# A four-layer kernel on eight cores: one semaphore at each stage border in place of block ends and barriers

## The edit

All blocks become parts of one straight stream for each engine. A thin object `Core` takes the place of `nc` and passes each stage's functions straight to the engines. At a border each engine drains, raises one new semaphore, and waits until it stands at five. The semaphores of a stage are no longer cleared at its end: GpSimd clears them in front of the next border. The last stage keeps one all-engine barrier.

```diff
+class Core:
+    ENGINES = 5
+    def __init__(self, nc):
+        self.nc = nc
...
+        self.borders, self.ended, self.last, self.passed = 0, [], [], []
+
+    def sync(self, f):
+        f(self.nc.sync)
...
+    def border(self):
+        self.borders += 1
+        arrived = self.nc.alloc_semaphore(f"arrived{self.borders}")
+        self.nc.clear_and_free_semaphores([*self.ended, *self.passed])
+        for eng in (self.nc.sync, self.nc.tensor, self.nc.scalar, self.nc.vector, self.nc.gpsimd):
+            eng.drain().then_inc(arrived, 1)
+            wait_apart(eng, arrived, self.ENGINES)
+        self.ended, self.passed, self.last = [], self.last, [arrived]
+
+    @contextmanager
+    def engines(self, last=False):
+        yield self
+        if last:
+            self.nc.all_engine_barrier()
+        else:
+            self.border()
+
+    def end(self):
+        self.nc.clear_and_free_semaphores([*self.passed, *self.last, *self.ended])
...
 @contextmanager
 def stage(nc, name):
...
         yield sb, ps, sem
-        nc.clear_and_free_semaphores(sems)
-        nc.all_engine_barrier()
+        nc.ended += sems
...
-        with nc.Block() as block:                 # in ten stages
+        with nc.engines() as block:
...
-        with nc.Block() as block:                 # in finish_attention, stages o2 and o3
+        with nc.engines(last=out is not None) as block:
...
-def program(nc, io):
+def program(bass_core, io):
+    nc = Core(bass_core)
...
+        nc.ended.append(written)
+    nc.end()
```

More of the change, by code:

```diff
@@ L43, with tensor, scalar, vector @@
 CLOCK_STEPS, CLOCK_TAIL, CLOCK_SCAN, CLOCK_FIRST = 8, 16, 16, 24
+class Core:
+    ENGINES = 5
+    def __init__(self, nc):
+        self.nc = nc
+        self.sbuf_tensor, self.psum_tensor, self.dram_tensor = nc.sbuf_tensor, nc.psum_tensor, nc.dram_tensor
+        self.alloc_semaphore = nc.alloc_semaphore
+        self.borders, self.ended, self.last, self.passed = 0, [], [], []
+    def sync(self, f):
+        f(self.nc.sync)
+    def tensor(self, f):
+        f(self.nc.tensor)
+    def scalar(self, f):
+        f(self.nc.scalar)
+    def vector(self, f):
+        f(self.nc.vector)
+    def gpsimd(self, f):
+        f(self.nc.gpsimd)
+    def border(self):
[15 more added lines that the diff above has]
+        self.nc.clear_and_free_semaphores([*self.passed, *self.last, *self.ended])
 @contextmanager
@@ L359, in wait_inputs @@
                 front.wait_emptied(eng, ("in", h, c))
-        with nc.Block() as block:
+        with nc.engines() as block:
             @block.sync
```

## What the kernel has to compute

```python
x = L0_attn_resid                       # (4, 1024, 128), float32
xn = _layernorm(x, axis=-1)
s = _L0_attn_ref(xn, ...)               # recurrent scan over 1024 tokens, 256 channels x 16 states
g = _silu(_L0_ffn_ref(xn, ...))         # 16 experts, 4 chosen, and a shared one
x = x + s * g
xn = _layernorm(x, axis=-1)
s = _L1_attn_ref(xn, ...)               # causal linear attention, 16 heads
g = _silu(_L1_ffn_ref(xn, ...))         # 160 experts, 8 chosen, and a shared one
x = x + s * g
xn = _layernorm(x, axis=-1)
s = _L2_attn_ref(xn, ...)               # softmax attention, 16 heads of 8
g = _silu(_L2_ffn_ref(xn, ...))         # 16 experts, 4 chosen
x = x + s * g
xn = _layernorm(x, axis=-1)
s = _L3_attn_ref(xn, ...)               # causal softmax attention with rotary positions
g = _silu(_L3_ffn_ref(xn, ...))         # 8 experts, 2 chosen, and a shared one
x = x + s * g
return x
```

## Baseline

| what | value |
|---|---|
| time, median of 3 runs | 1203.48 us (1200.35 to 1227.97) |
| span of the profiled execution, slowest core (4) | 1183.6 us |
| spans of the eight cores | 1172.8 to 1183.6 us |
| mean granted TensorE clock, by core | 0.925 to 0.940 |
| PE busy | 1030.1 us (87%) |
| DVE busy | 700.6 us (59%) |
| ACT busy | 520.9 us (44%) |
| POOL busy | 284.4 us (24%) |
| instructions | 12642 |

### Its profile

One profiled execution on the slowest core, in us unless ns is written; L12 is line 12 of the kernel. 1 busy time (PEld: TensorE's weight loads), 2 busy tenths in 40 slices (PEclk: granted clock), 3 DMA queues, 4 the chain that ended last, 5 costly groups with the idle time before them and its releaser, 6 DMA issues. The chain is left out here.

```text
span 1183.6 us, 12642 instructions; the slowest of 8 cores (1172.8 to 1183.6 us)
## 1 busy us (share of the span) xinstructions
PE 1030.1 (87%) x4002; PEld 411.9 (35%) x4002; DVE 700.6 (59%) x1203; ACT 520.9 (44%) x895; POOL 284.4 (24%) x421
## 2 busy tenths in 40 slices
PE   7687888888999999999995797999999576899994
PEld 4232222454343444344453221222222142344431
DVE  3778999586343334333335774777785174777723
ACT  5365666513334333433334353566665541144551
POOL 1245676320000000000000622223232010544421
PEclk9887999998998999999997966999998886999997
DMA  5301000212500000000006273000000046700000
GB/s 124 74 0 29 0 1 0 68 59 72 181 1 0 1 1 0 1 1 0 1 1 144 49 147 81 6 5 4 8 5 8 8 143 164 226 1 6 6 6 16
DMA packets 21298, 48.65 MB, mean 41 GB/s; under 512 B 8521, under 2 KB 11402, under 8 KB 19074
## 3 DMA queue, kind: packets, MB, share of 16 engines
q1 hardware_dynamic: 19480, 47.02, 15.7%
q10 hardware_dynamic: 216, 0.66, 0.3%
q0 software_dynamic: 1536, 0.16, 0.1%
HBM read 42.93 MB, written 3.16 MB: 39 GB/s over the span
## 5 line engine op out<-in xcount | busy, mean ns | idle before, releaser
L2535 ACT ACTIVATE a_prob<-a_score 128x512 f32<-128x512 f32 (+3 forms) x384 | 184.7, 547 | 127.4 <-PE a_score L2490 88.5
L1376 DVE TENSOR_TENSOR f_hid<-f_pw,f_sg 128x512 f32<-128x512 f32 x160 | 107.1, 689 | 199.6 <-PE f_pw L1224 100.7
L2580 DVE TENSOR_REDUCE a_mx<-a_ring 128x1 f32<-128x512 f32 x288 | 187.2, 684 | 51.6 <-PE a_ring L2473 50.0
L1317 ACT ACTIVATE f_sg<-f_pg 128x512 f32<-128x512 f32 x162 | 96.2, 597 | 191.4 <-PE f_pg L1264 191.4
L2473 PE MATMUL a_ring<-e_kst,e_qst 72*128 72x512 bf16 x352 | 136.7, 402 | 17.5 <-DMA e_qst<-scratch3q 5.3
L2490 PE MATMUL a_score<-e_qst,e_kst 75*128 75x512 bf16 (+3 forms) x384 | 137.9, 375 | 12.2 <-DMA e_qst<-a_mrow 7.8
L1264 PE MATMUL f_pg<-xn,f_late 128*128 128x512 f32 x216 | 112.3, 602 | 2.9 <-ACT f_sg L1317 2.9
L1233 PE MATMUL f_acc<-f_hid,f_late 128*128 128x512 f32 x216 | 114.2, 612 | 0.0
L1951 POOL MEMSET vst<- 128x2048 f32 x2 | 3.6, 1804 | 417.8 <-POOLq L64 417.8
L2507 PE MATMUL a_acc<-a_prob,vst 128*32 128x512 f32 (+3 forms) x768 | 98.1, 585 | 0.1
L2473 PEld LDWEIGHTS a_ring<-e_kst,e_qst 72*128 72x128 bf16 x352 | 35.3, 101 | 130.7 <-DVE a_mx L2580 62.3
(11 more groups left out here) (371 smaller groups left out, 1455.7 us busy)
## 6 DMA issues: line engine op xcount, KB each, us to landing
e_w<-in_e_w SPq DMA_DIRECT2D x10, 768.0 KB, 18.8
f_late<-in_e_w SPq DMA_DIRECT2D x6, 1152.0 KB, 16.2
wide<-table SPq DMA_DIRECT2D x24, 256.0 KB, 11.3
e_early<-in_e_w SPq DMA_DIRECT2D x3, 1152.0 KB, 10.9
wide<-table SPq DMA_DIRECT2D x16, 128.0 KB
e_qst<-scratch2q SPq DMA_DIRECT2D x9, 192.0 KB
e_kst<-scratch2k SPq DMA_DIRECT2D x27, 64.0 KB
e_kst<-scratch3k SPq DMA_DIRECT2D x27, 64.0 KB
```

Of the source, the lines that this page charges most:

```text
L1317: act.activation(sg[:, k % BUF, :], pg[:, k % 2, :], ACT.Silu).then_inc(sg_ready, 1)
L1376: dve.tensor_tensor(hid[:, k % BUF, :], pw[:, r % QUAD, :], sg[:, k % BUF, :], ALU.mult).then_inc(hid_ready, 1)
L2535: act.activation(prob[:, g % 2, hh, lows[g]:CH], score[:, n % NSC, 0:CH - lows[g]], ACT.Exp, scale=scale).then_inc(prob_ready, 1)
L2580: dve.tensor_reduce(mx[:, hh, qt, half:half + 1], slot[:, 0:k1 - k0], AX.X, ALU.max).then_inc(ring.emptied, 1)
```

## A guess before measuring

Within a stage TensorE (87% of the span) and its partners bound the kernel; the change acts only at borders and the end. Between gains of 8 and 19.5 us it took 13: 1203.5 - 13 = 1190.5 us, range 1181 to 1199.

## Measured

Run time went down by 0.74%.

| kernel | time, median | ratio to before | 95% interval |
|---|---|---|---|
| before, in the same comparison | 1205.44 us (8 runs) | | |
| changed | 1197.18 us (8 runs) | 0.9926 | 0.9908 to 0.9944 |

The account below looks back on a forecast made before the run.

Parts of the forecast that it names:

- That the borders are on the path and their time comes off one for one: At the ten borders and the end all engines stand still together, so whatever a border loses comes straight off the end.
- The price of a barrier, 0.35 us with the clear: At stage ends, one gathering with its clear was put at about 0.35 us, and there are 18 of them.
- The end of each block, taken at the same 0.35 us, with the jumps on top: At 11 block ends, each gathering was estimated at 0.35 us; jumps into and out of blocks would add further gain.
- The new border, put at 0.18 us as half of a barrier: One hop instead of two, so 0.18 us; ten of them and the barrier that stays cost 2.1 us.
- The first sum, 8 us: Borders and end: 29 gatherings at 0.35 us, 10.1 us, less 2.1 us for what stays, gain 8 us before jumps.
- The upper bound, 1.95 us for a border of one stage: From VectorE's idle time before the attention stages: a border falling from 1.95 to 0.2 us, ten give 17.5 us.
- Further barriers at six borders and the end, 2 us: Second barriers of six borders and the end give another 2 us on top of the 17.5 us.
- The rival, that rest keeps the clock up: Without stops TensorE's granted clock of 0.93 falls one or two hundredths, costing 11 to 22 us, for 1208 us; no separate chance.
- The absolute time: Whole kernel: 1203.5 us less a gain of 13 us gives 1190.5 us, range 1181 to 1199.

## Afterwards

### Why the prediction was right in its time, and where its sum was off

The main cause of the gain is that at each stage border a clear on GpSimd and an all-engine barrier stood on the path of all five engines. With these alone taken away, blocks and jumps kept, the kernel took 1198.5 us against 1207.3 (8.9 us less, interval 0.9881 to 0.9952), nearly the gain of the whole change, 9.9 us on that chip and 8.3 us in the first comparison (1205.4 to 1197.2). Cores at a like granted clock (0.885 to 0.895) say the same: a median span of 1199.6 us before, 1192.5 with these alone gone, 1191.4 in the changed kernel, and 1197.2 with the jumps alone gone.

- **That the borders are on the path and their time comes off one for one.** On the path: right. Dead time between the last operation of a stage and the first of the next fell by 11.4 us over ten borders (25.0 to 13.65, median core). One for one: not shown. The time fell by 8.3 us (interval 6.7 to 11.1) and by 9.9 us (8.9 to 15.0), and at a like clock by 8.2. Up to 3 us may be given back elsewhere; cores of one execution differ by up to 9 us, so this stays open.
- **The price of a barrier, 0.35 us with the clear.** Too small. It was read from ScalarE's drain to its last event, at the first and the last barrier of the program. From release to release the last barrier takes 0.40 us, and at the borders with more than one it is 0.43 to 0.63, because GpSimd's drain and clear (83 + 134 ns in the median) come before it can answer. Fifteen barriers with their clears taken away at the borders gave 8.5 us, 0.57 each.
- **The end of each block, taken at the same 0.35 us, with the jumps on top.** The gathering of a block was 0.18 us from drain to release, with 0.2 us of branch in front. A kernel in straight code that kept every barrier and clear had 1.2 us less dead time and a median 1.5 us lower: the jumps, which were to bring 5 of the 13 us, brought 1 to 2.4 (the last by cores at a like clock).
- **The new border, put at 0.18 us as half of a barrier.** Right in size: 0.16 us from the last operation to the next, where no transfer is awaited. There was luck in it, since the barrier that it was half of was priced too low. With sixteen such gatherings at each border a further one cost 0.21 to 0.23 us, since then no engine has arrived early.
- **The first sum, 8 us.** It lies close to the measured 8.3, but by luck: barriers at the borders priced too low, a gain at the end that didn't come, and 11.4 us of dead time that shortened the run by 8 to 10.
- **The upper bound, 1.95 us for a border of one stage.** This step failed and pulled the estimate of 13 us too high. 1.95 us was VectorE's idle time in front of the two attention stages. At these two borders SyncE arrives last, after its transfers have landed, and all engines together stood still for 1.9 and 2.1 us (core 4, where the idle time was read); a border of one stage without such a wait costs 1.06 us. The prediction said itself that other work could lie in the number, and still leaned halfway to it.
- **Further barriers at six borders and the end, 2 us.** Four borders had more than one, five extra barriers in all, 0.43 to 0.63 us each and 2.6 us together. The end gave nothing: seven clears in a row on GpSimd, 1.5 us, took the place of three barriers.
- **The rival, that rest keeps the clock up.** It said that without the stops the clock would fall and the kernel take 1208 us. The runs speak against it, and its sign was wrong. With sixteen gatherings at each border, 34 us more of stops, the time grew by 40 to 44 us. A core that was equally long at 0.81 of the clock in both kernels spent 207 instead of 164 us at 1.2 GHz, and its TensorE was busy for 1079.9 instead of 1069.2 us with the same matmuls. The Trainium skill, in "TensorE: Matmul & The Clock Gate", section "HAM oscillation — how this bites in real kernels", has idle time between matmuls put the array back to the half rate; the direction agrees.
- **The absolute time.** 1190.5 us was forecast and 1197.2 measured, inside the range of 1181 to 1199 but near its upper end. Of the difference 2 us is the kernel before, at 1205.4 in place of 1203.5 with more runs, and 4.7 us is the gain, 8.3 in place of 13.

### What to carry to other kernels

Read a border from the last operation of any engine to the next operation of any, not from one engine's idle time, which holds its wait for the others too. Then ask which engine arrived last: where it is the one that waits for transfers, a cheaper gathering doesn't shorten that wait. Of the 13.65 us of dead time that are left here, 12.6 lie at four such borders. Take housekeeping out of the stretch in which all engines wait: a semaphore clear of 0.1 to 0.2 us on one engine costs it on five, and a barrier around it again as much. Before two profiles are subtracted, set their clock side by side, and the span of each beside the time of its own execution.

### What the runs showed of the hardware

- A third level of the granted clock, 0.81 of full speed beside the 1.2 and 2.4 GHz, for about 290 us in all on a core, or 140, or not at all, in executions of one and the same kernel. The kernel before had a span of 1183.6 us without it and 1204.3 with it on all cores. In one execution of the changed kernel, cores 0, 1, 6 and 7 had it for 288 to 303 us and cores 2 to 5 for 139 to 146. The Trainium skill, in "TensorE: Matmul & The Clock Gate", section "Seeing it yourself", tells of a peak-current limiter that takes "the whole die to K/N = 13/16". The level agrees; here two cores of a die could have it for 290 us and the other two for 140, so the measurement decides.
- A gathering of five engines on one semaphore costs 0.16 us, from the last operation to the next, when one engine comes late, and 0.21 to 0.23 us when all come together.
- A clear of semaphores on GpSimd with an all-engine barrier behind it costs 0.40 to 0.63 us on the path of all engines.
- TensorE's drain at a border lasted 1.0 to 3.7 us and yet cost nothing: VectorE came last at six borders and SyncE at four. The drains of TensorE, VectorE and ScalarE ended 0.02 to 0.12 us after the last operation of their engine. The Trainium skill, in "PSUM — Partial Sum Buffer", section "Engine vs sequencer instructions", says that a drain waits for the engine to go fully idle; the trace agrees.
